# A two-layer graph network: one of 64 gather steps moved from GpSimd's indirect DMA to 128 single-row transfers of SyncE

## The chip, the cores and the metric

The kernel runs on one core of a Trainium2 chip. The metric is the time of one execution on the device, in microseconds (us); lower is better, and times are medians of several runs. The engines are TensorE (PE in the profile, its weight loads PEld), VectorE (DVE), ScalarE (ACT), GpSimd (POOL) and SyncE (SP); an engine's name with a q behind it is its instruction queue.

## What is computed

12,500 nodes with 48 features, 212,500 edges sorted by destination. Layer 0 takes a maximum over the edges of a node, layer 1 a sum of relu(source row + edge row); each result is added to the node's row and normalised.

```python
# layer 0
phi_all = h @ phi_w.T + phi_b
e = (h[dst] - h[src]) @ theta_w.T + theta_b + phi_all[src]
out = segment_max(e, dst)
x = layernorm(x + where(isneginf(out), 0, out))
# layer 1
m = relu(x[src] + edge_attr)
x = layernorm(x + (1 + eps) * x + segment_sum(m, dst))
```

## The kernel before

The edges lie over 128 partitions, 1661 steps in each: partition p holds edges 1661 p to 1661 p + 1660. The steps are worked off in chunks of T = 64: 24 full ones (MAIN), of which the pairs 1 to 11 run in a hardware loop over two slots (22 chunks), then a tail of 64, 37, 16 and 8 steps. Every buffer has two slots, one for even and one for odd chunks. Layer 1, which the change touches, follows the same pattern as layer 0.

In a chunk of layer 1 the node rows x1_rows[src] have to come into `gath`, 48 numbers for each of 64 steps and 128 partitions. They come in two ways. GpSimd gathers the first POOLED = 50 steps (`gather`, line 579; `from_table`, L550): one indirect DMA a step, 128 rows of 192 bytes, with addresses from `idx`. TensorE picks the last PICKED = 14 steps, two at a time in 7 groups: VectorE stages the source numbers (L896) and compares them with thresholds (L901), ScalarE widens the result (L490), TensorE multiplies it with the node table held on chip (L691), VectorE masks and sums the product into `gath` (L917, L924). `sum_chunk` (line 953) then waits for the picked groups (`evacuated`) and the gathered rows (`gathered`), adds the edge rows, which ScalarE copies from `edge` to PSUM (L511, L960), ScalarE applies relu (L515), and VectorE runs 48 scans (L872) along the steps, one for each feature. Between the additions and in the middle of the scans VectorE begins the picks of the next chunk (`begin`, `pick_step`).

SyncE feeds the loop. For each chunk it waits until the scan two chunks earlier is done, which frees the slot, and issues four transfers: addresses `idx` (L322), source numbers `srcs` for TensorE's way (L357), the store of the earlier chunk's scan (L344) and the edge rows (L366). GpSimd's gather waits for `idx` and for the same scan. In the tail SyncE issues the edge rows in parts (L437, L441). When all scans are done, GpSimd mends the rows that run over from one partition to the next and gathers the last edge of each node (L617), and the node stage writes the output (L448, L453).

`rows_done` gives the count that VectorE awaits on `gathered`: 16 for each step so far.

Of the kernel before, what the change touches and what calls it, by code (L numbers as in the profile page):

```python
# [5 lines left out]
def gnn_resnorm(nc, x, src, dst, src_t, edge_attr, theta_w, theta_b, phi_w, phi_b, eps, out, shapes):  # L6
# [4 lines left out]
    N, D, E = shapes  # L11
    P = 128
    STEPS = -(-E // P)
    LAST = E - (P - 1) * STEPS
    T = 64
# [43 lines left out]
    FIRST_PE, LAST_PE = 1, MAIN  # L59
    LAYER_GROUPS = (LAST_PE - FIRST_PE + 1) * GROUPS  # L60
    ROUND = 12582912.0
    HALVES = [(h * (SPAN * D // 2), (h + 1) * (SPAN * D // 2)) for h in range(2)]

    FULL_LOW, FULL_HIGH = slice(0, 112), slice(112, P - 1)
# [16 lines left out]

    src10_tiles = src10_dram.rearrange("(p t) -> p t", t=STEPS)
    src10_all = bass.AP(tensor=src10_dram.tensor, offset=0, ap=[[0, P], [1, STEPS * P]])
    tables = [rows[0:N, :].rearrange("(p n) d -> p (n d)", n=SPAN) for rows in (c_dram, x1_dram)]
    edge_all = bass.AP(tensor=edge_attr.tensor, offset=0, ap=[[STEPS * D, P], [1, LAST * D]])

    with ExitStack() as ctx:
# [6 lines left out]
        def sem(name):  # L94
            return ctx.enter_context(nc.semaphore(name))
# [72 lines left out]
        count, has_h = (diag[0:HI, h, :] for h in range(2))  # L168
        total, end_f = (hot_both[0:HI, h * P:(h + 1) * P] for h in range(2))
        end_i = lane_i[0:HI, :]  # L170

# [42 lines left out]
        gathered = [sem(f"gathered{s}") for s in range(2)]  # L216
        edge_loaded = [sem(f"edge_loaded{s}") for s in range(2)]
        edge_pad = sem("edge_pad")
        edge_moved = sem("edge_moved")
        added = sem("added")  # L220
        relued = sem("relued")
# [51 lines left out]
        def rows_done(layer, pair, slot):  # L273


            first = T if slot == 0 else POOLED
            rows_of = lambda j: POOLED if j == 0 else TAIL[j]
            all_tail = sum(rows_of(j) for j in range(slot, len(TAIL), 2))
            main = first + (PAIRS - 1) * POOLED
            before = layer * (main + all_tail) - (0 if slot else FROM_X)  # L280
            j = tail_number(pair, slot)
            if j is not None:
                return 16 * (before + main + sum(rows_of(i) for i in range(slot, j + 1, 2)))
            return pair * (16 * POOLED) + 16 * (before + first)

        def group_number(layer, pair, slot):
# [33 lines left out]
        def _(sp):  # L320
# [44 lines left out]
            def load_edges(slot, t0):  # L365
                sp.dma_start(edge[:, slot, :], edge_all[:, bass.ds(t0 * D, T * D)])\  # L366
                  .then_inc(edge_loaded[slot], 16)
# [50 lines left out]
            load_table(1)  # L418
            for slot in range(2):
                load_edges(slot, slot * T)  # L420
            with sp.Fori(1, PAIRS) as pair:
                for slot in range(2):
                    sp.wait_ge(scanned, at(1, pair, slot) - 1)
                    load_idx(1, pair, slot, pair * (2 * T) + slot * T, T)
                    load_srcs(slot, pair * (2 * T) + slot * T)
                    store(slot, pair * (2 * T) + (slot - 2) * T, T)
                    load_edges(slot, pair * (2 * T) + slot * T)
            for pair, slot, t0, n in tail_chunks:
                sp.wait_ge(scanned, at(1, pair, slot) - 1)
                load_idx(1, pair, slot, t0, n)  # L430
                if tail_number(pair, slot) == 0:
                    load_srcs(slot, t0)
                store(slot, *chunks_end[tail_number(pair, slot)])

                sp.wait_ge(edge_pad, slot + 1)
                for part in (FULL_LOW, FULL_HIGH):
                    sp.dma_start(edge[part, slot, 0:n * D], edge_full[part, t0 * D:(t0 + n) * D])\  # L437
                      .then_inc(edge_loaded[slot], 16)
                if t0 < LAST:
                    m = min(LAST - t0, n)  # L440
                    sp.dma_start(edge[P - 1:P, slot, 0:m * D], edge_last[:, t0 * D:(t0 + m) * D])\  # L441
                      .then_inc(edge_loaded[slot], 16)
# [104 lines left out]
        def _(pool):  # L547
# [41 lines left out]
            for layer in range(2):  # L589

                pool.wait_ge((c_stored, x1_stored)[layer], 16 * (len(C_PARTS) - 1, len(NODE_GROUPS))[layer])
                for slot in range(2):
                    gather(layer, 0, slot, (T, POOLED)[slot], first=layer == 0,
                           t_first=FROM_X if (layer, slot) == (0, 0) else 0)
                with pool.Fori(1, PAIRS) as pair:
                    for slot in range(2):
                        gather(layer, pair, slot, POOLED)
                for pair, slot, _, n in tail_chunks:
                    gather(layer, pair, slot, POOLED if tail_number(pair, slot) == 0 else n)

                for slot in range(2):
                    pool.wait_ge(scan_stored[slot], 16 * PER_SLOT * (layer + 1))
                if layer == 0:
                    pool.wait_ge(spread_kept, 3)
                pool.indirect_dma_start(fix[:, :], None, scan_dram,
                                        bass.IndirectOffsetOnAxis(ap=fix_i[:, :], axis=0)).then_inc(fix_loaded, 16)
                pool.wait_ge(fixed, layer + 1)
                pool.indirect_dma_start(scan_dram, bass.IndirectOffsetOnAxis(ap=fix_i[:, :], axis=0),
                                        fix[:, :], None).then_inc(fix_stored, 16)
                pool.wait_ge(fix_stored, 16 * (layer + 1))  # L610
                if layer == 0:
                    pool.wait_ge(ends_back, 32)


                for g, (k0, n) in enumerate(zip(GROUP_AT, NODE_GROUPS)):
                    for k in range(k0, k0 + n):
                        pool.indirect_dma_start(  # L617
                            rows_sb[:, k, :], None, scan_dram,
                            bass.IndirectOffsetOnAxis(ap=end_sb[:, k:k + 1], axis=0),
                        ).then_inc(node_rows[g], 16)  # L620
# [115 lines left out]
        def _(dve):  # L736
# [216 lines left out]
            def sum_chunk(pair, slot, t0, n, ahead=None, middle=None):  # L953
                make_flow(1, slot, t0, n)
                if has_picked(pair, slot):
                    dve.wait_ge(evacuated, group_number(1, pair, slot) + GROUPS)
                dve.wait_ge(gathered[slot], rows_done(1, pair, slot))
                for q, (a, b) in enumerate(pieces(n)):
                    dve.wait_ge(edge_moved, piece_at(pair, slot) + (q + 1))
                    dve.tensor_tensor(gath[:, slot, a:b], edge_ps[q % 2][:, 0:b - a], gath[:, slot, a:b],  # L960
                                      ALU.add).then_inc(added, 1)
                if ahead is not None:
                    ahead()
                dve.wait_ge(relued, at(0, pair, slot) + 1)
                scan_chunk(1, pair, slot, t0, n, middle=middle)
# [160 lines left out]
```

## Time and profile before

| what | value |
|---|---|
| median of 3 runs | 3723.86 us (3723.52 to 3725.63) |
| the profiled execution's own time | 3727.4 us |
| its span, first to last instruction | 3725.7 us |
| TensorE busy | 3089.4 us (83%) |
| GpSimd busy | 2744.2 us (74%) |
| VectorE busy | 2650.1 us (71%) |
| ScalarE busy | 1008.0 us (27%) |
| granted TensorE clock, mean | 0.92 of full speed |
| layer 1's loop, about | 2010 to 3480 us |

Busy time is the sum over an engine's instructions. A wait is idle time of an engine, put down to what ended it; "issue" means that the engine waited for nothing that the profile shows. SyncE has no busy column: its transfers show as the time that its queue spent on issuing each, and its register operations stand in the source view of a line. How long the data then take is in the DMA view, as time to landing.

### The profile page before, as it was taken

To read this page: it belongs to the slowest core of one execution; us is meant where nothing else is said; L and a number is where in the kernel's file an instruction comes from. 1 tells how busy PE (TensorE), PEld (TensorE's weight loads), DVE (VectorE), ACT (ScalarE), POOL (GpSimd) and SP (SyncE) were. 2 spreads that over 40 slices of the span, in tenths; PEclk is the share of its full clock that TensorE was granted. 3 is DMA by queue.
4 is the path that set the end of the run, shared out by engine and by line. 5 is a ranking of instruction groups with operands and counts; after the bars stand their busy time and mean duration, and the time that the engine had idled before them with its cause. 6 is when DMAs were issued, how large, how long until landed. Compare 5 with 4: busy or idle time off the path is not lost.

```text
span 3725.7 us, 43628 instructions
## 1 busy us (share of the span) xinstructions
PE 3089.4 (83%) x15322; PEld 2654.8 (71%) x15322; DVE 2650.1 (71%) x4816; ACT 1008.0 (27%) x570; POOL 2744.2 (74%) x2867
## 2 busy tenths in 40 slices
PE   4799999999999999991006999999999999999600
PEld 3688888888888888880005888888888888888500
DVE  4888888888888888884234767676776767576724
ACT  2222222222222222220022333333333333333300
POOL 7777777777777777774777777777777777777667
PEclk8899999999999999995558999999999999999855
DMA  5122121212112121211132232323232323222221
GB/s 134 41 47 61 42 64 42 64 42 64 42 42 63 42 64 42 64 37 48 35 89 60 70 87 59 98 59 98 59 98 59 98 59 89 67 70 70 69 50 42
DMA packets 122854, 235.03 MB, mean 63 GB/s; under 512 B 57392, under 2 KB 104209, under 8 KB 112783
## 3 DMA queue, kind: packets, MB, share of 16 engines
q0 software_dynamic: 91200, 70.22, 12.5%
q1 hardware_dynamic: 31496, 163.26, 12.2%
q10 hardware_dynamic: 64, 0.59, 0.1%
q14 instruction: 72, 0.59, 0.1%
q8 instruction: 22, 0.36, 0.0%
HBM read 144.45 MB, written 89.43 MB: 63 GB/s over the span
## 4 chain that ended last, share of the span: by engine, by line
PE 17%; DVE 16%; issue 9%; POOL 8%; ACT 3%; DMA 1%; DVEq 0%; POOLq 0%; ACTq 0%
PE ps_c L691 17%; DVE scan L872 8%; POOL rows_sb L617 5%; DVE rows_sb L901 3%; DVE rows_sb L917 3%; POOL gath L550 3%; ACT node_wide L490 2%; DVE gath L960 1%; DVE ps_t L896 1%; ACT ps_hist L511 1%; ACT ps_t L511 0%; DVE mask L908 0%; DMA gath<-x_rows,idx 0%; DVE spread L1082 0%; DVE gath L924 0%
## 5 line engine op out<-in xcount | busy, mean ns | idle before, releaser
L691 PE MATMUL ps_c<-table,node_wide 125*128 125x480 f32 x13440 | 2967.5, 381 | 305.1 <-issue 200.7
L691 PEld LDWEIGHTS ps_c<-table,node_wide 125*128 125x128 f32 x13440 | 2512.2, 188 | 714.9 <-issue 217.3
L550 POOL DMA_INDIRECT gath<-x_rows,idx x1325 | 1261.8, 952 | 420.8 <-issue 402.1
L550 POOL DMA_INDIRECT gath<-c_rows,idx x1283 | 1226.4, 956 | 455.5 <-issue 384.8
L490 ACT ACTIVATE node_wide<-rows_sb 128x2560 fp32r<-128x2560 bf16 x336 | 787.9, 2346 | 2105.5 <-DVE rows_sb L901 2105.5
L917 DVE TENSOR_TENSOR rows_sb<-ps_c,mask 128x960 f32<-128x960 f32 x336 | 387.4, 1153 | 599.1 <-PE ps_c L691 590.2
L872 DVE TENSOR_TENSOR_SCAN scan<-ps_t,scan,gath 128x64 f32<-128x64 f32 (+1 forms) x2496 | 610.2, 327 | 5.9 <-ACT gath L515 4.6
L901 DVE TENSOR_TENSOR rows_sb<-ps_t,threshold 128x2560 bf16<-128x2560 int16 x336 | 501.0, 1491 | 11.7
L924 DVE TENSOR_REDUCE gath<-rows_sb 128x96 f32<-128x960 f32 x336 | 387.5, 1153 | 11.6
L617 POOL DMA_INDIRECT rows_sb<-scan_rows,end_sb x196 | 206.8, 1055 | 63.5 <-issue 62.0
L827 DVE TENSOR_TENSOR hot_both<-ps_t,dst_lo 128x1024 bf16<-128x1024 f32 x208 | 251.9, 1211 | 0.0
L830 DVE TENSOR_TENSOR hot_both<-ps_t,dst_hi 128x784 bf16<-128x784 f32 x208 | 200.0, 962 | 0.0
L679 PEld LDWEIGHTS ps_hist<-hot_both 128*98 128x98 bf16 x1661 | 114.3, 129 | 38.7 <-DVE hot_both L830 25.2
L960 DVE TENSOR_TENSOR gath<-ps_t,gath 128x512 f32<-128x512 f32 (+1 forms) x79 | 54.5, 690 | 120.7 <-ACT ps_t L511 63.7
L679 PE MATMUL ps_hist<-hot_both 128*98 128x128 bf16 x1661 | 122.1, 226 | 18.4 <-DVE hot_both L830 18.1
L522 ACT ACTIVATE hot_both<-rows_sb 128x1536 f32<-128x1536 f32 (+3 forms) x10 | 9.9, 986 | 350.7 <-DVE rows_sb L1009 350.7
L896 DVE TENSOR_SCALAR ps_t<-srcs 128x128 int32<-128x128 int32 x336 | 95.3, 284 | 8.7 <-ACT table L480 8.6
L731 PE MATMUL ps_m<-ident,scan 128*48 128x128 f32 x2 | 0.8, 408 | 107.7 <-DVE scan L864 107.7
L515 ACT ACTIVATE gath<-gath 128x3072 f32<-128x3072 f32 (+3 forms) x28 | 72.4, 2586 | 44.4 <-DVE gath L960 44.4
L731 PEld LDWEIGHTS ps_m<-ident,scan 128*48 128x48 f32 x2 | 0.2, 115 | 108.2 <-DVE scan L864 108.2
L998 DVE TENSOR_TENSOR rows_sb<-rows_sb,spread 128x1536 f32<-128x1536 f32 (+3 forms) x5 | 5.8, 1155 | 89.0 <-DMA rows_sb<-scan_rows,end_sb 89.0
L1002 DVE TENSOR_TENSOR rows_sb<-rows_sb,has_sb 128x1536 f32<-128x1536 f32 (+3 forms) x5 | 5.8, 1152 | 88.5 <-DMA rows_sb<-scan_rows,end_sb 88.5
(111 smaller groups left out, 516.8 us busy)
## 6 DMA issues: line engine op xcount, KB each, us to landing
scan_rows<-scan SPq DMA_DIRECT2D x50, 1536.0 KB, 7.9
spread<-edge_attr SPq DMA_DIRECT2D x24, 1536.0 KB
srcs<-src_tenth SPq DMA_DIRECT2D x48, 448.0 KB, 4.4
gath<-x_rows,idx POOLq DMA_INDIRECT x1325
gath<-c_rows,idx POOLq DMA_INDIRECT x1283
rows_sb<-scan_rows,end_sb POOLq DMA_INDIRECT x196, 2.4
rows_sb<-c_rows SPq DMA_DIRECT2D x1, 2343.8 KB
rows_sb<-x_rows SPq DMA_DIRECT2D x1, 2343.8 KB
```

What stands on the lines that cost most here:

```text
L490: act.activation(node_wide[:, side, :, :, :], hot_node[:, side, :, :, :], ACT.Copy)\
L550: pool.indirect_dma_start(gath[:, slot, t * D:(t + 1) * D], None, table, bass.IndirectOffsetOnAxis(ap=idx[:, slot, t:t + 1], axis=0),).the ...
L617: pool.indirect_dma_start(rows_sb[:, k, :], None, scan_dram, bass.IndirectOffsetOnAxis(ap=end_sb[:, k:k + 1], axis=0),).then_inc(node_rows ...
L679: mm = pe.matmul(ps_hist[0:HI, 0:P], hot_hi[:, slot, t, :], hot_lo[:, slot, t, :], start=False, stop=last and t == n - 1, skip_group_check ...
L691: mm = pe.matmul(acc[side][:, g, :], node_wide[0:TP, side, j, g, :], table[0:TP, part, j * W_ROW:(j + 1) * W_ROW], start=(j, part) == (0, ...
L827: dve.tensor_tensor(hot_lo[:, slot, 0:n, :], lane.unsqueeze(1).to_broadcast([P, n, P]), dst_lo[:, bass.ds(t0, n)].unsqueeze(2).to_broadcas ...
L830: dve.tensor_tensor(hot_hi[:, slot, 0:n, :], lane[:, 0:HI].unsqueeze(1).to_broadcast([P, n, HI]), dst_hi[:, bass.ds(t0, n)].unsqueeze(2).t ...
L872: ins = dve.tensor_tensor_scan(out=scan[:, slot, f:n * D:D], data0=flow[slot][:, 0:n], data1=gath[:, slot, f:n * D:D], initial=scan[:, 1 - ...
L896: dve.tensor_scalar(src_w.bitcast(i32), srcs[:, slot, i * w:(i + 1) * w].bitcast(i32), 0, None, ALU.bitwise_or).then_inc(staged, 1)
L901: dve.tensor_tensor(hot_node[:, (slot + 1 + i) % 2, :, :, :], src_w.rearrange("p (g e) -> p g e", g=GROUP).unsqueeze(1).to_broadcast([P, J ...
L917: dve.tensor_tensor(picked.rearrange("p (g d r) -> p g d r", g=GROUP, d=D), acc[(slot + 1 + i) % 2].rearrange("p g (d r) -> p g d r", d=D) ...
L924: dve.tensor_reduce(gath[:, slot, t * D:(t + GROUP) * D].rearrange("p (g d) -> p g d", d=D), picked.rearrange("p (g d r) -> p g d r", g=GR ...
```

## The change

In layer 1's loop GpSimd gathers 49 steps of a chunk instead of 50. The step left out, number 49, is brought by SyncE: after `load_idx` it loads that step's 128 addresses from `src_t` (the transposed source numbers) into one partition of `lane_i` (`load_row_idx`), waits for them ahead of the edge load, and in `gather_rows` loads them into 16 registers at a time and issues 128 transfers of one row of 192 bytes each, from x1_rows to one partition of `gath`. VectorE waits for their semaphore `rows_gathered` ahead of the edge additions. `rows_done` is corrected for the missing step. The first two chunks and the tail stay as they are.

```diff
--- before.py
+++ after.py
@@ -59,6 +59,9 @@
     FIRST_PE, LAST_PE = 1, MAIN
     LAYER_GROUPS = (LAST_PE - FIRST_PE + 1) * GROUPS
     ROUND = 12582912.0
+
+    SP_STEPS = 1
+    AT_ONCE = 16
     HALVES = [(h * (SPAN * D // 2), (h + 1) * (SPAN * D // 2)) for h in range(2)]
 
     FULL_LOW, FULL_HIGH = slice(0, 112), slice(112, P - 1)
@@ -81,6 +84,7 @@
 
     src10_tiles = src10_dram.rearrange("(p t) -> p t", t=STEPS)
     src10_all = bass.AP(tensor=src10_dram.tensor, offset=0, ap=[[0, P], [1, STEPS * P]])
+    src_by_step = bass.AP(tensor=src_t.tensor, offset=0, ap=[[1, 1], [1, STEPS * P]])
     tables = [rows[0:N, :].rearrange("(p n) d -> p (n d)", n=SPAN) for rows in (c_dram, x1_dram)]
     edge_all = bass.AP(tensor=edge_attr.tensor, offset=0, ap=[[STEPS * D, P], [1, LAST * D]])
 
@@ -168,6 +172,7 @@
         count, has_h = (diag[0:HI, h, :] for h in range(2))
         total, end_f = (hot_both[0:HI, h * P:(h + 1) * P] for h in range(2))
         end_i = lane_i[0:HI, :]
+        row_idx = [lane_i[32 * s:32 * s + 1, 0:SP_STEPS * P] for s in range(2)]
 
 
 
@@ -216,6 +221,8 @@
         gathered = [sem(f"gathered{s}") for s in range(2)]
         edge_loaded = [sem(f"edge_loaded{s}") for s in range(2)]
         edge_pad = sem("edge_pad")
+        row_idx_loaded = sem("row_idx_loaded")
+        rows_gathered = [sem(f"rows_gathered{s}") for s in range(2)]
         edge_moved = sem("edge_moved")
         added = sem("added")
         relued = sem("relued")
@@ -280,7 +287,10 @@
             before = layer * (main + all_tail) - (0 if slot else FROM_X)
             j = tail_number(pair, slot)
             if j is not None:
-                return 16 * (before + main + sum(rows_of(i) for i in range(slot, j + 1, 2)))
+                return 16 * (before + main - layer * (PAIRS - 1) * SP_STEPS
+                             + sum(rows_of(i) for i in range(slot, j + 1, 2)))
+            if layer == 1 and not isinstance(pair, int):
+                return pair * (16 * (POOLED - SP_STEPS)) + 16 * (before + first)
             return pair * (16 * POOLED) + 16 * (before + first)
 
         def group_number(layer, pair, slot):
@@ -418,13 +428,32 @@
             load_table(1)
             for slot in range(2):
                 load_edges(slot, slot * T)
+            row_regs = [sp.alloc_register(f"row{k}") for k in range(AT_ONCE)]
+
+            def load_row_idx(slot, t0):
+                sp.dma_start(row_idx[slot], src_by_step[:, bass.ds((t0 + (POOLED - SP_STEPS)) * P, SP_STEPS * P)])\
+                  .then_inc(row_idx_loaded, 16)
+
+            def gather_rows(slot):
+
+                for i in range(0, SP_STEPS * P, AT_ONCE):
+                    sp.load(row_regs, row_idx[slot][:, i:i + AT_ONCE])
+                    for k in range(AT_ONCE):
+                        t, p = (i + k) // P + POOLED - SP_STEPS, (i + k) % P
+                        row = sp.snap(row_regs[k], min_val=0, max_val=N - 1)
+                        sp.dma_start(gath[p:p + 1, slot, t * D:(t + 1) * D], x1_dram[bass.ds(row, 1), :])\
+                          .then_inc(rows_gathered[slot], 16)
+
             with sp.Fori(1, PAIRS) as pair:
                 for slot in range(2):
                     sp.wait_ge(scanned, at(1, pair, slot) - 1)
                     load_idx(1, pair, slot, pair * (2 * T) + slot * T, T)
+                    load_row_idx(slot, pair * (2 * T) + slot * T)
                     load_srcs(slot, pair * (2 * T) + slot * T)
                     store(slot, pair * (2 * T) + (slot - 2) * T, T)
+                    sp.wait_ge(row_idx_loaded, pair * 32 + (slot - 1) * 16)
                     load_edges(slot, pair * (2 * T) + slot * T)
+                    gather_rows(slot)
             for pair, slot, t0, n in tail_chunks:
                 sp.wait_ge(scanned, at(1, pair, slot) - 1)
                 load_idx(1, pair, slot, t0, n)
@@ -594,7 +623,7 @@
                            t_first=FROM_X if (layer, slot) == (0, 0) else 0)
                 with pool.Fori(1, PAIRS) as pair:
                     for slot in range(2):
-                        gather(layer, pair, slot, POOLED)
+                        gather(layer, pair, slot, POOLED - layer * SP_STEPS)
                 for pair, slot, _, n in tail_chunks:
                     gather(layer, pair, slot, POOLED if tail_number(pair, slot) == 0 else n)
 
@@ -955,6 +984,8 @@
                 if has_picked(pair, slot):
                     dve.wait_ge(evacuated, group_number(1, pair, slot) + GROUPS)
                 dve.wait_ge(gathered[slot], rows_done(1, pair, slot))
+                if not isinstance(pair, int):
+                    dve.wait_ge(rows_gathered[slot], pair * (16 * SP_STEPS * P))
                 for q, (a, b) in enumerate(pieces(n)):
                     dve.wait_ge(edge_moved, piece_at(pair, slot) + (q + 1))
                     dve.tensor_tensor(gath[:, slot, a:b], edge_ps[q % 2][:, 0:b - a], gath[:, slot, a:b],
```

## Rows read from the trace of the kernel before

**Rows 1.** The page: span, and busy time, share and instructions of each engine.
```profile
span 3725.7 us, 43628 instructions
PE 3089.4 (83%) x15322; PEld 2654.8 (71%) x15322; DVE 2650.1 (71%) x4816; ACT 1008.0 (27%) x570; POOL 2744.2 (74%) x2867
```

**Rows 2.** The windows view, loop of layer 1: length, then each engine's busy time.
```profile
2010.00:3480.00 1470.00, 1418.83 (x6462) 1206.81 (x6461) 1007.56 (x1934) 519.63 (x322) 1111.77 (x1176) 1.00 0.28 76
```

**Rows 3.** The waits of VectorE there: us in total, times, longest.
```profile
DVE rows_sb L917 <- PE ps_c L691: 380.2, 92, 5.7
DVE gath L960 <- ACT ps_t L511: 63.7, 23, 2.9
```

**Rows 4.** VectorE's timeline, layer 1: start, us, instruction, idle before it.
```profile
1985.79 0.69 DVE L960 TENSOR_TENSOR gath<-ps_t,gath 128x512 f32<-128x512 f32 x1 [39.27 <-DMA gath<-x_rows,idx]
...
3560.59 0.69 DVE L960 TENSOR_TENSOR gath<-ps_t,gath 128x512 f32<-128x512 f32 x1 [10.49 <-DMA gath<-x_rows,idx]
...
3571.08 0.56 DVE L960 TENSOR_TENSOR gath<-ps_t,gath 128x384 f32<-128x384 f32 x1 [3.54 <-DMA gath<-x_rows,idx]
```

**Rows 5.** The waits of GpSimd, 1900 to 3620 us.
```profile
POOL gath L550 <- issue: 401.5, 1317, 0.3
POOL gath L550 <- DMA idx<-src: 9.3, 5, 4.4
```

**Rows 6.** GpSimd's timeline: a gather in the loop, one in the tail.
```profile
2299.79 0.95 POOL L550 DMA_INDIRECT gath<-x_rows,idx  x1 [0.30 <-issue]
...
3489.48 0.95 POOL L550 DMA_INDIRECT gath<-x_rows,idx  x1 [4.41 <-DMA idx<-src]
```

**Rows 7.** SyncE's timeline in the loop: start us, us, transfer.
```profile
2010.28 0.35 SPq L322 DMA_DIRECT2D idx<-src  x1
...
2264.84 0.33 SPq L322 DMA_DIRECT2D idx<-src  x1
...
2265.94 0.35 SPq L344 DMA_DIRECT2D scan_rows<-scan  x1
2266.49 0.34 SPq L366 DMA_DIRECT2D spread<-edge_attr  x1
...
3411.74 0.34 SPq L322 DMA_DIRECT2D idx<-src  x1
```

**Rows 8.** The lines view, 2200 to 2400 us: busy, mean ns, idle before.
```profile
L691 PE MATMUL ps_c<-table,node_wide 125*128 125x480 f32 x878 | 193.1, 380 | 7.4 <-ACT node_wide L490 7.4
```

**Rows 9.** The source view of L366: ns min/median/max, first and last start.
```profile
L366 SPq DMA_DIRECT2D spread<-edge_attr x24: 332/335/422, 1895.4 to 3349.9; - x24
L366 SPq FUSED_REGOPS  x22: 42/43/43, 2011.8 to 3349.7; - x22
L366 SPq MOVE spread<-edge_attr x22: 29/29/29, 2011.9 to 3349.8; - x22
```

**Rows 10.** The source view of L441, edges of one partition.
```profile
L441 SPq DMA_DIRECT2D spread<-edge_attr x1: 248/248/248, 3479.7 to 3479.7; - x1
```

**Rows 11.** The source view of L463, x of one partition.
```profile
L463 ACTq DMA_DIRECT2D x_sb<-x x1: 229/229/229, 4.4 to 4.4; - x1
```

**Rows 12.** The DMA view: transfer, count, KB each, median us to landing.
```profile
scan_rows<-scan SPq DMA_DIRECT2D x50, 1536.0 KB, 7.9
...
srcs<-src_tenth SPq DMA_DIRECT2D x48, 448.0 KB, 4.4
...
end_sb<-last_edge SPq DMA_DIRECT2D x1, 49.0 KB, 2.0
```

**Rows 13.** SyncE's timeline at the start of the kernel.
```profile
7.10 15.89 SPq L339 DMA_DIRECT2D scan<-dst  x1
```

**Rows 14.** VectorE's timeline in the loop: srcs staged, edges added.
```profile
2290.86 0.28 DVE L896 TENSOR_SCALAR ps_t<-srcs 128x128 int32<-128x128 int32 x1
...
2304.24 0.69 DVE L960 TENSOR_TENSOR gath<-ps_t,gath 128x512 f32<-128x512 f32 x1 [2.77 <-ACT ps_t L511]
```

**Rows 15.** The source view of L453, the output's last partition.
```profile
L453 SPq DMA_DIRECT2D out<-rows_sb x2: 1037/1044/1051, 3640.9 to 3685.4; - x2
```

## The prediction, made before the changed kernel was seen

> **What bounds the kernel now.** I read the page's head first: the profiled execution has a span of 3725.7 us [rows 1]; its own time is 3727.4 us, 3.5 us above the median of the three runs, 3723.86. I work against 3727.4 and take 3.5 off at the end. Then I read the second layer's loop as one stretch: from 2010 to 3480 us TensorE is busy 1419 of 1470 us, VectorE 1008, GpSimd 1112 [rows 2]. What the change relieves, GpSimd, is therefore not the fullest engine, and what it loads, SyncE, has no busy column, so its instructions have to be looked at by themselves.
>
> The waits tell who is late. In that stretch VectorE waits 380.2 us for TensorE's picked groups and 63.7 us for ScalarE's copies of the edge rows [rows 3], and the list has no wait for gathered rows. In the whole layer there are three: 39.27 us before the first chunk's additions, 10.49 and 3.54 us in the tail [rows 4]. So in no chunk of the loop is a gather the last thing to arrive. GpSimd in turn never waits for a scan: all it shows is 0.3 us between two gathers, and 9.3 us for addresses (idx) [rows 5]. One gather takes 0.95 us and 0.30 before it [rows 6], 1.25 together, so 50 take 62.5 us.
>
> The period of the loop is read off SyncE, which issues idx for a chunk as soon as the scan two chunks earlier is done: the first such issue of the loop is at 2010.28, the one after its last chunk at 3411.74, 22 chunks later, 63.70 us each [rows 7]. TensorE's seven groups of 40 matmuls fill it: in 200 us it stands still 7.4 us, all of it for ScalarE's widening [rows 8]. The chain is pick, widen, matmul, evacuate; GpSimd's 62.5 us lies beside it.
>
> **The change, part by part.** (1) Removed: one gather in each of 22 chunks, 22 x 1.25 = 27.5 us of GpSimd [rows 6]. Worth on the path: nothing. In the loop its cover is TensorE's 63.70 us, above 62.5 before and 61.25 after. In the tail GpSimd has already run out of work: it waits 4.41 us before the 37-step chunk, for an idx transfer that SyncE issues only after the loop's last scan [rows 6]. If it comes to that point earlier it waits longer. After that nothing of it is changed.
>
> (2) Added on VectorE: one wait per chunk on rows_gathered, ahead of the edge additions. Queued behind it on VectorE are the additions, the relu's release, the next chunk's mask, its first two evacuations and hot groups, and the scan, hence TensorE too. It is free as long as the rows are there.
>
> (3) Added on SyncE, per chunk: one small transfer for 128 addresses, a wait for it, 8 loads of 16 registers, 128 one-row transfers with their address arithmetic. All of it is serial on one queue. Before, SyncE did four transfers in a chunk, spaced 0.55 us, and then slept until the next scan [rows 7]. So the question is whether this fits into 63.70 us.
>
> One row. A transfer of 128 partitions takes 0.335 us on SyncE, with a register operation of 0.043 and a move of 0.029 ahead of it [rows 9]; from the end of the store to the start of the edge load, which holds those two and their gaps, it is 2266.49 - 2266.29 = 0.20 us [rows 7]. Transfers of one partition into on-chip memory took 0.248 and 0.229 us [rows 10, 11]. So a row is 0.25 + 0.20 = 0.45 us at the low end. At the high end it is 0.335 + 0.20 and another 0.06 for one more move (the snapped register) with its gap, 0.60. I take 0.25 + 0.20 + 0.03 = 0.48, since direction and size are those of the one-partition rows: 128 x 0.48 = 61.4 us (57.6 to 76.8). That alone nearly fills the period.
>
> One load of 16 registers. No such instruction is in the trace. From below it costs a register operation, 0.04 us [rows 9]; from above a whole small transfer to its landing, 2.0 us [rows 12], since here the queue has to wait for memory. It is a read without descriptors, but a round trip all the same, so I take the middle, 1.0: 8 us a chunk (0.3 to 16).
>
> The Trainium skill, page "DMA: Bandwidth & Descriptors", section "Latency and other measured facts", puts a floor of about 600 ns under a tensor_load, which it names as the cost to be spread over several values; with it as the whole price of a load, my estimate would be 4.8 us a chunk instead of 8, and the forecast about 70 us lower.
>
> The rest. Five ordinary transfers instead of four at 0.55 us less the last gap, about 2.6 us [rows 7]. The wait for the 128 addresses: they are issued 1.1 us before the edge load's turn, a small transfer lands after 2.0 [rows 12], so 1.0 us (0.3 to 2.0).
>
> Sum per chunk on SyncE: 61.4 + 8 + 2.6 + 1.0 = 73.0 us. Low 57.6 + 0.3 + 2.6 + 0.3 = 60.8, high 76.8 + 16 + 2.6 + 2.0 = 97.4. A queue that is full can also hold the issue back: one transfer of the start sat 15.89 us on SyncE behind a dozen others [rows 13]. Here 1.5 MB of store and 1.5 MB of edges stand ahead of the rows, and the store lands after 7.9 us [rows 12]. I count nothing for it, because rows stack up slowly, one in 0.48 us; at worst it is some 8 us a chunk, inside the high end.
>
> What is queued behind the rows: SyncE's next wait on a scan, and after it the next chunk's idx, srcs, store and edges. So a SyncE that needs 73.0 us falls back 73.0 - 63.7 = 9.3 us a chunk against the rest, and takes the others with it once the cover is used. The cover, counted at the chunk whose idx goes out at 2264.84: its srcs are needed by VectorE's staging at 2290.86 [rows 14]. They will be issued 1.1 us after idx and land 4.4 later [rows 12], at 2270.3, so 20.5 us to spare. Its rows are needed one period after the addition at 2304.24, at 2367.9 [rows 14], and land at 2264.8 + 73 + 2 = 2339.8, 28 us to spare; idx for GpSimd has more than that, as 49 gathers of 1.25 and a landing of 2 us need 63 of the 101 us before that addition. The first to be late is srcs, after two chunks. From there the loop runs at SyncE's pace, and the added wait of (2) is never the late one.
>
> Time: 22 x 9.3 = 205, less 20.5 of cover, +184 us. 3727.4 + 184 - 3.5 = **3908 us**. Own range of this case: from 66 us a chunk (+30) to 88 us (+514), 3750 to 4240.
>
> **Rivals.** A: the forecast, SyncE's queue becomes the bound, 62%.
>
> B: a load fetches its registers one after the other, each at the price of a short instruction that leaves the engine, about the one-partition transfer's 0.23 us [rows 11]: 128 x 0.23 = 29.4 us instead of 8. A chunk then takes 94.4 us, 22 x 30.7 - 20.5 = +655, 4379 us. Against it: all 16 lie side by side in one partition. 15%.
> On this the Trainium skill, page "Runtime: NRT & Kernel Launch", section "Instruction fetch mechanics", says that a load costs about 200 ns for every register even in bulk; that would be 25.6 us a chunk and, as an estimate, some 4295 us. No row here shows a load.
>
> C: it fits. With the low prices SyncE needs 60.8 us, under 63.7, and even 64.6 is swallowed by 20.5 us of cover over 22 chunks. Then TensorE still sets the period, 3724 us, no change. It decides at 64.6 us a chunk. For it: the static one-partition transfers are short; against it: 0.45 us a row leaves 64.6 - 57.6 - 2.9 = 4.1 us for eight loads, 0.5 us each. 12%.
>
> D: a row costs like the other one-partition transfer, the 1.04 us of the output's last partition [rows 15]. Then 128 x 1.24 = 159 us and a chunk takes 170, 22 x 106 = +2320, about 6040 us. Against: it goes the other way, out of the chip's memory, in 32 pieces. 6%.
>
> E, on the other side: faster. It needs GpSimd to be what the end waits for, so that its 27.5 us shorten the path: 3697 us at most. It decides where a gather of the loop lands after VectorE has come to its additions; the waits show this for no loop chunk, and in the tail GpSimd waits for idx [rows 3 to 6]. 3%. Else 2%.
>
> **How the numbers follow.** The forecast is A's, 3908. The range 3720 to 4300 holds A, C and the lower part of B, and leaves out D, E and the rest of B, some two in ten. A measurement here tells about 0.2%, 7 us, from no change. Faster 0.03 (E), same 0.12 (C), slower 0.85.
>
> **What will show it.** The time between two idx issues of SyncE in the second loop: 73 us for A, 63.7 for C, 94 for B. The source view of the row line: 0.25 us a transfer, and the spacing of two rows, 0.48. The load's duration, 1.0 us. No free time on SyncE before its scan waits from the third chunk on. VectorE late for srcs at its staging copy or for edges at the additions, GpSimd waiting for idx in every chunk, and TensorE's share of the loop down from 97% to about 84%. Wrong I would be if rows are issued in under 0.45 us, if a load costs under 0.5 us, or if the ring stalls the issue.

## The result and the profile after

The changed kernel takes 3917.31 us (median of 4 runs, 3914.53 to 3918.61) against 3724.74 us before, a ratio of 1.0515 with a 95% interval of 1.0497 to 1.0533: 193 us slower. Its profiled execution took 3914.53 us, the lowest of the four. The page's head, as in [rows 1]:

```profile
span 3912.8 us, 52329 instructions
...
PE 3128.0 (80%) x15322; PEld 2691.6 (69%) x15322; DVE 2650.3 (68%) x4816; ACT 1008.0 (26%) x570; POOL 2720.2 (70%) x2845
```

GpSimd has 24 us less to do, and the span is 187 us longer. The page's chain of work that ended last, shares of the span by engine and by line:

```profile
SPq 30%; issue 14%; POOL 8%; DVE 2%; PE 1%; DMA 1%; ACT 0%; POOLq 0%; DVEq 0%
SPq L444 19%; SPq L440 7%; POOL rows_sb L646 5%; SPq L443 3%; POOL gath L579 3%; PE ps_c L720 1%; DVE scan L901 1%; SPq L332 0%; SPq L376 0%; SPq L354 0%; SPq L367 0%; SPq L434 0%; DVE rows_sb L946 0%; DVE rows_sb L930 0%; DVE gath L991 0%
```

SyncE's queue, which is not in the chain of the kernel before, now holds 30% of it: the row transfers (L444), the register loads (L440) and the address arithmetic (L443). The loop of layer 1 in the windows view, the counterpart of [rows 2]:

```profile
2010.00:3670.00 1660.00, 1457.41 (x6464) 1243.40 (x6463) 1015.29 (x1941) 522.01 (x323) 1084.93 (x1148) 0.93 0.25 69
```

TensorE does the same matmuls, busy for 1457 us of 1660, where it was busy for 1419 of 1470: 88% instead of 97%. The waits of VectorE in this stretch, as in [rows 3]:

```profile
DVE rows_sb L946 <- PE ps_c L720: 316.1, 82, 5.7
DVE ps_t L925 <- DMA srcs<-src_tenth: 225.3, 20, 15.2
DVE gath L991 <- ACT ps_t L540: 63.6, 23, 2.9
```

A wait that did not exist stands in second place: 225.3 us for srcs, at VectorE's staging copy. Its 20 waits are those of the last 19 of the loop's 22 chunks and of the first chunk of the tail. There is none for gathered rows, neither GpSimd's nor SyncE's. The waits of GpSimd over the layer, as in [rows 5]:

```profile
POOL gath L579 <- issue: 390.3, 1279, 0.5
POOL gath L579 <- DMA idx<-src: 231.4, 21, 14.9
```

From the fifth chunk of the loop on it runs out of addresses in every chunk, 231.4 us in all where it was 9.3. Both srcs and idx come from SyncE. SyncE's timeline, as in [rows 7]; L434 is the transfer of the 128 addresses, and the row transfers of one chunk are merged into one line of 128:

```profile
2009.21 0.35 SPq L332 DMA_DIRECT2D idx<-src  x1
...
2156.16 0.37 SPq L332 DMA_DIRECT2D idx<-src  x1
...
2227.35 0.36 SPq L332 DMA_DIRECT2D idx<-src  x1
2227.93 0.24 SPq L434 DMA_DIRECT2D lane_i<-src_t  x1
2228.36 0.36 SPq L367 DMA_DIRECT2D srcs<-src_tenth  x1
2228.91 0.37 SPq L354 DMA_DIRECT2D scan_rows<-scan  x1
2229.47 0.34 SPq L376 DMA_DIRECT2D spread<-edge_attr  x1
2234.83 63.44 SPq L444 DMA_DIRECT2D gath<-x_rows  x128
...
2302.89 0.36 SPq L332 DMA_DIRECT2D idx<-src  x1
...
3616.44 0.37 SPq L332 DMA_DIRECT2D idx<-src  x1
```

From the first idx of the loop to the one after it, 3616.44 - 2009.21 = 1607.2 us for 22 chunks, 73.06 us each, where it was 63.70. The rows of a chunk with seven of its eight loads between them take 63.44 us, by themselves almost as much as the whole period before. The source views of the lines of a row and of the load (ns, least, median and most), as in [rows 9]:

```profile
L444 SPq MOVE gath<-x_rows x2816: 29/29/37, 2016.7 to 3615.9; - x188
L444 SPq DMA_DIRECT2D gath<-x_rows x2816: 224/225/1296, 2016.8 to 3616.0; - x188
...
L443 SPq FUSED_REGOPS  x2816: 44/44/50, 2016.6 to 3615.9; - x188
...
L440 SPq TENSOR_LOAD <-lane_i x176: 1221/1230/5035, 2011.8 to 3608.0; - x176
```

And the chain over the turn of the loop, start and length in us, which here stays with SyncE's queue and the transfer of addresses that it waits for:

```profile
2151.61 2.52 issue
2154.36 1.80 issue
2156.16 0.37 SPq L332
2156.78 1.71 DMA lane_i<-src_t
2158.66 0.34 SPq L376
2159.04 4.59 SPq L440
2163.81 0.29 SPq L444
...
2168.93 0.23 SPq L444
2169.35 0.23 SPq L444
```

Here the rest can be read: two stretches without work, 2.52 and 1.80 us, at the branch back to the loop's start, then the transfers, then a first load of 4.59 us where the others take 1.23, and rows that start every 0.42 us.

Last, the DMA queues of the page (packets, MB, share of 16 engines):

```profile
q1 hardware_dynamic: 37172, 163.83, 11.8%
...
q14 instruction: 168, 1.38, 0.1%
```

The rows and their addresses add 5676 packets to SyncE's queue and hardly any time: 12.2% of 3725.7 us before, 11.8% of 3912.8 us now. That speaks against traffic as what costs the time; a run below tests it.

### The profile page after: what moved, and what is told of

Its sections match the earlier page's. It is cut to its first block, busy times and chain, and to the rows that moved or that the text cites. A ratio compares the mean times of both kernels' runs of the same rounds, so it can differ in the third digit from the quotient of the medians.

```text
span 3912.8 us, 52329 instructions
## 1 busy us (share of the span) xinstructions
PE 3128.0 (80%) x15322; PEld 2691.6 (69%) x15322; DVE 2650.3 (68%) x4816; ACT 1008.0 (26%) x570; POOL 2720.2 (70%) x2845
## 3 DMA queue, kind: packets, MB, share of 16 engines
q1 hardware_dynamic: 37172, 163.83, 11.8%
## 4 chain that ended last, share of the span: by engine, by line
SPq 30%; issue 14%; POOL 8%; DVE 2%; PE 1%; DMA 1%; ACT 0%; POOLq 0%; DVEq 0%
SPq L444 19%; SPq L440 7%; POOL rows_sb L646 5%; SPq L443 3%; POOL gath L579 3%; PE ps_c L720 1%; DVE scan L901 1%; SPq L332 0%; SPq L376 0%; SPq L354 0%; SPq L367 0%; SPq L434 0%; DVE rows_sb L946 0%; DVE rows_sb L930 0%; DVE gath L991 0%
## 5 line engine op out<-in xcount | busy, mean ns | idle before, releaser
L720 PE MATMUL ps_c<-table,node_wide 125*128 125x480 f32 x13440 | 3006.9, 384 | 448.7 <-ACT node_wide L519 247.3
L720 PEld LDWEIGHTS ps_c<-table,node_wide 125*128 125x128 f32 x13440 | 2549.6, 191 | 860.5 <-issue 331.1
L579 POOL DMA_INDIRECT gath<-x_rows,idx x1303 | 1238.7, 951 | 631.8 <-issue 390.9
L925 DVE TENSOR_SCALAR ps_t<-srcs 128x128 int32<-128x128 int32 x336 | 95.5, 284 | 234.0 <-DMA srcs<-src_tenth 225.3
L540 ACT ACTIVATE ps_t<-spread 128x512 f32<-128x512 f32 (+1 forms) x79 | 46.9, 594 | 78.8 <-DVE gath L991 78.8
```

The lines of the kernel that those rows point to most:

```text
L579: pool.indirect_dma_start(gath[:, slot, t * D:(t + 1) * D], None, table, bass.IndirectOffsetOnAxis(ap=idx[:, slot, t:t + 1], axis=0),).the ...
L720: mm = pe.matmul(acc[side][:, g, :], node_wide[0:TP, side, j, g, :], table[0:TP, part, j * W_ROW:(j + 1) * W_ROW], start=(j, part) == (0, ...
```

## The experiments

**Theory.** SyncE's serial time for a chunk is the new period. Whatever it exceeds 63.7 us by is paid in each of 22 chunks, less a cover used up once. **Rivals:** the small transfers as traffic; VectorE's new wait on rows that land late; an effect of the removed gather. All periods below are (idx after the loop - first idx of the loop) / 22 on SyncE's timeline.

### The gather removed, nothing in its place

```diff
-                    load_row_idx(slot, pair * (2 * T) + slot * T)
-                    sp.wait_ge(row_idx_loaded, pair * 32 + (slot - 1) * 16)
-                    gather_rows(slot)
...
-                if not isinstance(pair, int):
-                    dve.wait_ge(rows_gathered[slot], pair * (16 * SP_STEPS * P))
```

> The gather taken from GpSimd and nothing put in its place: in layer 1's loop GpSimd gathers 49 steps, SyncE brings none, step 49 keeps old rows (that part of the computation is left out). Theory (GpSimd is beside the path, SyncE's added work is the whole cost): no change, 3724.7 us, within 3 us; GpSimd waits longer for idx in the tail. Rival (the removed gather shortens or shifts the path, and the added work hides that): up to 22 x 1.25 = 27.5 us faster, 3697 us.

Measured: 3723.93 us, ratio 1.0000 (0.9991 to 1.0009), period 63.70 us. GpSimd's wait for idx over the layer:

```profile
POOL gath L576 <- DMA idx<-src: 41.8, 12, 12.3
```

41.8 us where it was 9.3: what GpSimd saves it waits away. The removed gather is worth nothing.

### One load instead of eight

```diff
-                    sp.load(row_regs, row_idx[slot][:, i:i + AT_ONCE])
+                    if i == 0:
+                        sp.load(row_regs, row_idx[slot][:, i:i + AT_ONCE])
```

> The changed kernel with one register load a chunk instead of eight, its 16 registers used eight times, so the same 16 rows come eight times (the other rows of step 49 are left out). Transfers, bytes and VectorE's wait stay as they are. Theory (the loop runs at SyncE's serial time): 73.06 - 7 x 1.26 = 64.2 us a chunk, at the edge of the 63.7 us that TensorE needs; 22 x 0.5 us less the cover, so 3724 to 3732 us. Rival (the 2816 small transfers themselves, as traffic or as late rows, cost the time): the traffic is the same, so the time stays near 3917 us.

Measured: 3724.32 us, ratio 1.0002 (0.9992 to 1.0011), period 64.17 us. All 128 transfers are still there, VectorE still waits for them, and the loss is gone. That rules out traffic. On rows that land late it says less, since they are issued earlier here than in the changed kernel; the next run tests that.

### The rows put aside, no wait in the loop

```diff
-                        sp.dma_start(gath[p:p + 1, slot, t * D:(t + 1) * D], x1_dram[bass.ds(row, 1), :])\
+                        sp.dma_start(hot_both[p:p + 1, slot * D:(slot + 1) * D], x1_dram[bass.ds(row, 1), :])\
...
-                if not isinstance(pair, int):
-                    dve.wait_ge(rows_gathered[slot], pair * (16 * SP_STEPS * P))
...
             for slot in range(2):
+                dve.wait_ge(rows_gathered[slot], (PAIRS - 1) * (16 * SP_STEPS * P))
                 dve.memset(edge[:, slot, :], 0.0).then_inc(edge_pad, 1)
```

> The changed kernel, but SyncE's 128 rows go to a tile that the loop doesn't use, and VectorE waits for them once, after the loop, not in every chunk (step 49's rows are left out). SyncE's instructions are the same in number and kind. Theory (SyncE is late with the next srcs and idx): the same time as the changed kernel, 3917 us within 5. Rival (VectorE's new wait, on rows that land late, is what holds the loop): back to 3725 us, or at least well under 3850.

Measured: 3915.8 us, ratio 1.0517 (1.0501 to 1.0533), period 73.16 us. VectorE's wait for srcs is the same as in the changed kernel:

```profile
DVE ps_t L925 <- DMA srcs<-src_tenth: 226.5, 20, 14.4
```

The new wait on VectorE costs nothing. What is late is what stands behind the rows on SyncE.

### 112 rows

```diff
-                for i in range(0, SP_STEPS * P, AT_ONCE):
+                for i in range(0, 112, AT_ONCE):
...
-                    dve.wait_ge(rows_gathered[slot], pair * (16 * SP_STEPS * P))
+                    dve.wait_ge(rows_gathered[slot], pair * (16 * 112))
```

> Seven loads and 112 rows a chunk instead of eight and 128 (16 rows of step 49 are left out). Theory: 73.06 - 16 x 0.425 - 1.26 = 65.0 us a chunk, 22 x 1.3 = 29 us less the cover of 13 to 20 us, so 3734 to 3741 us: an eighth less work takes away over nine tenths of the loss. Rival (cost in proportion to the rows, as traffic would have it): seven eighths of 193 us remain, 3893 us.

Measured: 3736.79 us, ratio 1.0036 (1.0022 to 1.0049), period (3437.68 - 2006.17) / 22 = 65.07 us. 22 x (65.07 - 63.70) = 30 us, and 12.5 of them show, so the cover is 17.6 us. VectorE's wait for srcs now begins only in the fifteenth chunk of the loop, at 2926.94 us, when that is used up:

```profile
DVE ps_t L925 <- DMA srcs<-src_tenth: 25.7, 9, 5.6
```

An eighth of the rows less, with their load, took away 180 of 193 us, as a threshold does and a cost in proportion doesn't.

### 64 rows

```diff
-                for i in range(0, SP_STEPS * P, AT_ONCE):
+                for i in range(0, 64, AT_ONCE):
...
-                    dve.wait_ge(rows_gathered[slot], pair * (16 * SP_STEPS * P))
+                    dve.wait_ge(rows_gathered[slot], pair * (16 * 64))
```

> Four loads and 64 rows a chunk (the other 64 rows of step 49 are left out). Theory: 73.06 - 64 x 0.425 - 4 x 1.26 = 40.8 us a chunk, far below 63.7: 3724 us. Rival (proportional to the rows): 3820 us. Beside it, the 4.3 us that SyncE loses at the branch back of the loop in the changed kernel: if that is the fetch of a body too long for what is held, it shrinks to under 1 us with half the body, and the instruction queue's packets go back from 168 to near 72; if it is the branch, it stays.

Measured: 3724.3 us, ratio 0.9997 (0.9986 to 1.0007), period 63.71 us; the time is as expected. The branch back was not: it still costs 2.4 to 2.7 us, though the part ahead of the first transfer is down from 1.8 to 0.34 us, and the instruction queue still brings more than before. The branch and the first instruction behind it, and the queue:

```profile
L447 SPq COMPARE_BRANCH  x1: 50/50/50, 2112.0 to 2112.0; - x1
L447 SPq FUSED_REGOPS  x1: 50/50/50, 2114.5 to 2114.5; - x1
...
q14 instruction: 135, 1.11, 0.1%
```

So half the body is still too long, or length is not the cause. The next run tells.

### 32 rows

The same edit with 32 for 64.

> Two loads and 32 rows a chunk (the other 96 rows of step 49 are left out). For the time: 3724 us, as with 64 rows. For the branch back of the loop, which costs SyncE 2.4 us and another 1.8 us ahead of its first transfer in the changed kernel, 2.5 and 0.34 us with 64 rows, and 0.19 and 0.13 in the kernel before: if the cause is the body's length, a quarter of the body brings it to 0.3 us in all and the instruction queue's packets from 168 (135 with 64 rows) to 72; if any body with register loads has it, it stays at 2.4.

Measured: 3722.8 us in one run, period 63.70 us. The branch back costs 0.20 us and 0.13 ahead of the first transfer, as before the change, and the instruction queue's packets are back at 74, against 72 in the kernel before:

```profile
L447 SPq COMPARE_BRANCH  x1: 50/50/50, 2094.6 to 2094.6; - x1
L447 SPq FUSED_REGOPS  x1: 50/50/50, 2094.9 to 2094.9; - x1
...
q14 instruction: 74, 0.61, 0.1%
```

It goes with the body's length and not with the register loads as such: the run with one row behind each load, below, has all eight loads in a short body, and its branch back costs 0.20 us as well. The Trainium skill, page "Runtime: NRT & Kernel Launch", section "Instruction fetch mechanics", says that a taken branch to a place that is no longer held makes the engine wait for a fetch; the packets of that queue agree, 168 with 128 rows, 135 with 64, 74 with 32. That the fetch itself takes the 2.4 us is argued from these counts, not shown.

### 144 rows

```diff
-                for i in range(0, SP_STEPS * P, AT_ONCE):
-                    sp.load(row_regs, row_idx[slot][:, i:i + AT_ONCE])
+                for i in range(0, 144, AT_ONCE):
+                    sp.load(row_regs, row_idx[slot][:, i % P:i % P + AT_ONCE])
...
-                        t, p = (i + k) // P + POOLED - SP_STEPS, (i + k) % P
+                        t, p = POOLED - SP_STEPS, (i + k) % P
...
-                        sp.dma_start(gath[p:p + 1, slot, t * D:(t + 1) * D], x1_dram[bass.ds(row, 1), :])\
+                        sp.dma_start(gath[p:p + 1, slot, t * D:(t + 1) * D] if i < P else hot_both[p:p + 1, slot * D:(slot + 1) * D], x1_dram[bass.ds(row, 1), :])\
...
-                    dve.wait_ge(rows_gathered[slot], pair * (16 * SP_STEPS * P))
+                    dve.wait_ge(rows_gathered[slot], pair * (16 * 144))
```

> Nine loads and 144 rows: the first 16 rows of each chunk are fetched once more, into a tile beside; the result is that of the reference. Theory (time above the threshold is linear in SyncE's work): 73.06 + 16 x 0.425 + 1.26 = 81.1 us a chunk, 22 x 8.06 = 177 us more than the changed kernel, 4094 us. Rival (in proportion to the rows): an eighth of 193 us more, 3941 us.

Measured: 4092.48 us (two runs), ratio 1.0987 (1.0965 to 1.1009), period (3795.46 - 2007.43) / 22 = 81.27 us. Sixteen rows more cost 175 us, sixteen fewer had saved 180. The law holds on both sides of the changed kernel.

### SyncE's part alone

The kernel with the rows put aside, and GpSimd's gather as before:

```diff
-                return 16 * (before + main - layer * (PAIRS - 1) * SP_STEPS
-                             + sum(rows_of(i) for i in range(slot, j + 1, 2)))
-            if layer == 1 and not isinstance(pair, int):
-                return pair * (16 * (POOLED - SP_STEPS)) + 16 * (before + first)
+                return 16 * (before + main + sum(rows_of(i) for i in range(slot, j + 1, 2)))
...
-                        gather(layer, pair, slot, POOLED - layer * SP_STEPS)
+                        gather(layer, pair, slot, POOLED)
```

> SyncE's part alone: all its loads and 128 rows as in the changed kernel, the rows into a tile beside, while GpSimd gathers all 50 steps as before the change, so nothing is relieved. Theory (GpSimd is beside the path on both sides of the change): 3917 us within 5, since 62.5 us of GpSimd fit into SyncE's 73. Rival (the relief of GpSimd wins back a part of it): up to 27 us above, 3944 us.

Measured: 3915.31 us, ratio 1.0511 (1.0494 to 1.0529), period 73.19 us. With all 50 gathers back on GpSimd the time is that of the changed kernel. Its two parts add up: nothing from GpSimd, everything from SyncE.

### The first load ahead of the store and the edges

```diff
                     load_row_idx(slot, pair * (2 * T) + slot * T)
+                    sp.wait_ge(row_idx_loaded, pair * 32 + (slot - 1) * 16)
                     load_srcs(slot, pair * (2 * T) + slot * T)
+                    sp.load(row_regs, row_idx[slot][:, 0:AT_ONCE])
                     store(slot, pair * (2 * T) + (slot - 2) * T, T)
-                    sp.wait_ge(row_idx_loaded, pair * 32 + (slot - 1) * 16)
                     load_edges(slot, pair * (2 * T) + slot * T)
...
-                    sp.load(row_regs, row_idx[slot][:, i:i + AT_ONCE])
+                    if i:
+                        sp.load(row_regs, row_idx[slot][:, i:i + AT_ONCE])
```

> The wait for the addresses and the first of the eight loads moved ahead of the store and the edge load, behind srcs; all else as in the changed kernel. If the first load is slow because of the store and the edge rows, it falls from 4.7 to about 1.3 us, the wait for the addresses costs about 1.2 more, so some 2.2 us a chunk are won: 73.06 to 70.9, 22 x 2.2 = 48 us, 3869 us. If it is slow for coming first after any transfers, nothing is won: 3917 to 3943 us. Either way the time follows SyncE's period.

Measured: 3898.97 us, ratio 1.0465 (1.0447 to 1.0482), period 72.39 us. SyncE's timeline at a chunk's start, and the seven later loads:

```profile
2154.23 0.37 SPq L332 DMA_DIRECT2D idx<-src  x1
2154.85 0.25 SPq L434 DMA_DIRECT2D lane_i<-src_t  x1
2156.45 0.36 SPq L367 DMA_DIRECT2D srcs<-src_tenth  x1
2158.20 0.37 SPq L354 DMA_DIRECT2D scan_rows<-scan  x1
2158.76 0.34 SPq L376 DMA_DIRECT2D spread<-edge_attr  x1
2159.30 3.58 SPq L445 DMA_DIRECT2D gath<-x_rows  x4
...
L441 SPq TENSOR_LOAD <-lane_i x154: 1219/1231/1411, 2022.0 to 3592.8; - x154
```

Part of the expectation holds: ahead of the store the first load takes 1.17 us instead of 4.7. But only 0.67 us a chunk are won, not 2.2. The wait for the addresses took 1.35 us before srcs, as expected, and the first four rows behind the edge load now take 3.58 us together, where four take 3 x 0.42 + 0.23 = 1.49: about 2.1 us of the stall went from the load to the rows. So behind the store and the edge load SyncE is held up at whatever comes next, for some 2 us at rows and 3.5 at a load.

### Loads of 32 registers

```diff
-    AT_ONCE = 16
+    AT_ONCE = 32
```

> Four loads of 32 registers instead of eight of 16, all 128 rows. If a load has one price whatever it brings, 4 x 1.26 = 5.0 us a chunk go, 22 x 5.0 = 111 us, 3806 us. If each register has its price, 1.23 / 16 = 0.077 us, a load of 32 takes 2.4 us and the time stays at 3917 us, less some 5. The theory of the bound holds in both: 3724 + 22 x (period - 63.7) less 13 to 20 us.

Measured: 3891.17 us, ratio 1.0443 (1.0426 to 1.0461), period 72.15 us. The source view of the load:

```profile
L440 SPq TENSOR_LOAD <-lane_i x88: 2112/2122/6725, 2010.9 to 3579.7; - x88
```

Neither price fits alone. A straight line through 2.12 us for 32 and 1.23 for 16 registers has 0.056 us a register and 0.34 us a load; two sizes give the line and can't test it. By it four loads of 32 save 4 x 0.34 us, and the first one of a chunk, at 6.15 to 6.73 us, gives a part back.

### One row behind each load

```diff
-                    for k in range(AT_ONCE):
+                    for k in range(1):
...
-                    dve.wait_ge(rows_gathered[slot], pair * (16 * SP_STEPS * P))
+                    dve.wait_ge(rows_gathered[slot], pair * (16 * (SP_STEPS * P // AT_ONCE)))
```

> Eight loads a chunk with one row behind each, so eight rows (the other 120 of step 49 are left out). Time: 3724 us, SyncE needs some 20 us. The first load should take 4.7 us. If it waits only for what SyncE has just handed over (the edge load), the second, 0.5 us behind it, takes 1.23 us; if loads are slow while store and edge rows are moving, some 8 us from their issue, the second and the third take over 2 us too.

Measured: 3724.42 us in one run, period 63.70 us. The loads (least, median and most):

```profile
L440 SPq TENSOR_LOAD <-lane_i x176: 1186/1205/4974, 2011.9 to 3364.8; - x176
```

In the chunk at 2136 us they take 4.86, 1.23, 1.19, 1.20 us and so on: only the first is slow, and the second follows 0.5 us behind it. The windows view shows what moved during the second load and during the fifth (last number, GB/s):

```profile
2144.40:2145.60 1.20, 1.20 (x7) 1.06 (x6) 1.20 (x1) 0.00 (x0) 0.90 (x2) 1.00 0.99 408
2149.50:2150.70 1.20, 1.20 (x8) 1.02 (x7) 0.00 (x0) 0.00 (x0) 0.90 (x1) 1.00 0.22 37
```

At 408 GB/s the load took 1.23 us, at 37 GB/s 1.21. So moving data do not make a load slow; what is slow is what comes directly behind the store and the edge load. What holds it there, no run shows.

### The run that did not do what it should

Eight loads and no row, in one run.

```diff
                     sp.load(row_regs, row_idx[slot][:, i:i + AT_ONCE])
-                    for k in range(AT_ONCE):
-                        t, p = (i + k) // P + POOLED - SP_STEPS, (i + k) % P
-                        row = sp.snap(row_regs[k], min_val=0, max_val=N - 1)
-                        sp.dma_start(gath[p:p + 1, slot, t * D:(t + 1) * D], x1_dram[bass.ds(row, 1), :])\
-                          .then_inc(rows_gathered[slot], 16)
```

> The transfer of the 128 addresses and all eight loads stay, the 128 rows are left out (so is that part of the computation), and VectorE waits for none. The loads follow each other directly behind the edge load. Theory on the time: SyncE needs some 4.7 + 7 x 1.25 + 4 = 17 us a chunk, no change, 3724 us. On the first load of a chunk, which takes 4.6 to 4.8 us in the changed kernel where the other seven take 1.23: if it only waits for what SyncE has just handed over to the transfers' side, the second load, right behind it, takes 1.23; if loads are slow as long as the store and the edge rows are moving, some 8 us, the second and third are slow too.

Measured: 3726.06 us, and in the profile not one load: with no use for their registers they were not in the program. It shows only that the transfer of 128 addresses a chunk is free. Its question on the loads was answered by the run before.

### All periods and times together

| kernel | period, us a chunk | 22 x (period - 63.70) | median, us | over its before |
|---|---|---|---|---|
| gather removed | 63.70 | 0 | 3723.93 | -0.4 |
| 64 rows | 63.71 | 0 | 3724.30 | -1.7 |
| one load | 64.17 | 10.3 | 3724.32 | 0.0 |
| 112 rows | 65.07 | 30.1 | 3736.79 | 12.5 |
| loads of 32 | 72.15 | 185.9 | 3891.17 | 165.2 |
| first load early | 72.39 | 191.2 | 3898.97 | 173.0 |
| the changed kernel | 73.06 | 205.9 | 3917.31 | 192.6 |
| rows aside | 73.16 | 208.1 | 3915.80 | 191.5 |
| SyncE's part alone | 73.19 | 208.8 | 3915.31 | 191.1 |
| 144 rows | 81.27 | 386.5 | 4092.48 | 368.3 |

In the seven slower kernels the third column less the last is the cover: 13 to 21 us, 18 in the middle, while the excess goes from 30 to 387. With one load the excess is under it, and nothing shows. The kernels with a single run each, 32 rows, one row behind each load and no row, are left out; their periods are 63.70, 63.70 and 63.71 us.

None of these versions is faster than the kernel before beyond the noise, and the profile says why: TensorE's seven groups set 63.7 us, and GpSimd's relief gives them nothing.

## Why the prediction was right, and where it was not

**What bounds the kernel.** Right. GpSimd lies beside the path: removing its gather changed nothing (1.0000), and giving it back to the changed kernel changed nothing either.

**The wait on VectorE.** Right: no wait for rows in the list, and the same time without it.

**SyncE becomes the bound, at 73.0 us a chunk.** The mechanism was right and so was the sum, 73.06 measured, but the sum came out by luck: its terms missed in opposite directions.

| term, us a chunk | predicted | measured | from |
|---|---|---|---|
| 128 rows | 61.4 | 54.8 | 63.44 less 7 x 1.23 in the chunk at 2227.35; 0.42 us from one row to the next, 0.43 with the short stalls between |
| 8 loads | 8.0 | 13.3 | 7 x 1.23 + 4.7 |
| five ordinary transfers | 2.6 | 2.6 | first transfer to the load, 2.88 in the chunk at 2156.16, 2.50 in the next, mean of 22 |
| wait for the addresses | 1.0 | in the 2.6 | 0.3 in the chunk at 2156.16, none in the next |
| branch back | none | 2.0 | (2.52 + 1.80) at 10 turns, over 22 chunks |
| sum | 73.0 | 73.06 | with 0.4 of gaps around the loads and between the chunks |

The row was mis-sized first: the transfer took 0.225 us, not 0.25, and the register that `sp.snap` returns needed no move of its own, so that a row has one register operation of 0.044 and one move of 0.029. The 0.45 us that I had as the low end was already too high by 0.02. With the row right and all else as predicted the sum would have been 66.4 us and the forecast 3763 us, far too low. The load was mis-sized the other way: 1.23 us for the seven, near the 1.0 taken as a middle, but 4.7 for the first. That excess is a hold-up of the kind that the prediction named for a full queue and counted at nothing "because rows stack up slowly"; it comes not behind the rows, but behind the store and the edge load just ahead. That a queue was full, no run shows. The branch back was not thought of at all. Two of the three signs that the prediction gave for being wrong came true, rows in under 0.45 us and an issue that stalls, and they cancelled.

**The cover.** Predicted 20.5 us, with srcs as the first to be late. The wait for srcs is there from the fourth chunk on, the one for idx from the fifth, the one for rows is not. The spans give 205.9 - 187.1 = 18.8 us, the medians 13.3. (The 101 us that the prediction had for idx are 2367.9 - 2264.8 = 103; nothing hangs on it.)

**The time.** Predicted 3908, measured 3917, 9 us off on a move of 193. TensorE's share of the loop came out at 88%, not 84%: its clock fell and its matmuls took longer, which the prediction had not counted.

**The rivals.** A load that pays for every register at 0.23 us (B) fell: 0.056 us a register. On the rule of the Trainium skill, page "Runtime: NRT & Kernel Launch", section "Instruction fetch mechanics", about 200 ns a register, the measurement decides: 16 registers of one row come in 1.23 us. The floor of about 600 ns for a load, from the page "DMA: Bandwidth & Descriptors", section "Latency and other measured facts", is kept by every load here, but as the whole price it falls short by half for 16 registers; no run loaded a single one. That it fits (C) fell by 8.5 us a chunk, although seven loads fewer, or 16 rows fewer with their load, bring it there or nearly: its threshold of 64.6 us lies between the runs at 64.17 (no change) and 65.07 (12.5 us). A row at 1.04 us (D) fell. Faster (E) fell with the removed gather.

## What to carry to other kernels

A queue that seems idle has a capacity like an engine: before work is moved to it, multiply its issue time by the count and compare with the period, because all that stands behind it in the queue, here the next chunk's srcs and idx, is late by the excess in every round. Relief is worth something only for the engine whose wait ends last; here that was TensorE, and the 27.5 us taken from GpSimd bought nothing. When a sum agrees with the measurement, compare its terms one by one: here 6.6 and 1.0 us too much cancelled against 5.3, 2.0 and 0.4 too little.

## What the hardware showed that was not expected

- A register load of SyncE from on-chip memory took 1.23 us for 16 registers and 2.12 for 32, and about 3.5 us more directly behind two transfers of 1.5 MB; the next load, with 408 GB/s moving, took 1.23 again. Put ahead of them it took 1.17 us, and the rows behind them stalled for 2.1 us instead.
- A transfer of one row of 192 bytes takes SyncE 0.225 us, 0.42 with the arithmetic of its address, and two packets: 2816 rows and 22 address transfers added 5676.
- With a loop body of 128 rows a chunk SyncE lost 4.3 us at each branch back, with 64 rows about 2.8, with 32 rows 0.3, as before the change.
- TensorE's granted clock in the loop fell from a mean of 1.00 [rows 2] to 0.93 of full speed. In the changed kernel it stood still up to 13.2 us at a time. After one such wait, of 12.03 us until 2312.55, the windows view has a clock of 0.50 (1.2 of 2.4 GHz), and from 2318 on 1.00 again:

```profile
2304.00:2316.00 12.00, 3.45 (x9) 2.90 (x10) 5.83 (x7) 4.28 (x2) 7.99 (x9) 0.50 0.86 318
```

  TensorE's busy time rose by 39 us over the kernel (3128.0 against 3089.4). No part of that shows in the end: the time follows SyncE's period, as in the table above.
